# LN(x) statistics of a gated attention and feed-forward block: the joining of even and odd halves moved from VectorE to GpSimd, four tiles at once

**Profiler page.** One profiled execution on the slowest core, in us unless ns is written; L12 is line 12 of the kernel. 1 busy time (PEld: TensorE's weight loads), 2 busy tenths in 40 slices (PEclk: granted clock), 3 DMA queues, 4 the chain that ended last, 5 costly groups with the idle time before them and its releaser, 6 DMA issues.

```text
span 214.4 us, 2923 instructions
## 1 busy us (share of the span) xinstructions
PE 181.4 (85%) x1077; PEld 111.0 (52%) x1077; DVE 147.6 (69%) x268; ACT 112.1 (52%) x152; POOL 53.1 (25%) x92
## 2 busy tenths in 40 slices
PE   0480097647899999899899999999999999999994
PEld 0220096435776777344688744444764444484444
DVE  0799999997848599979994855798675561005623
ACT  2189888897777924249847965412104631212200
POOL 3178699492000000050008050001714000000000
PEclk9999999996999999999999999999999999999999
DMA  3999999000020240527980028876006884000752
GB/s 98 346 387 387 387 295 262 3 2 0 0 52 0 49 40 12 98 47 138 132 276 3 0 49 157 166 145 171 0 0 71 169 178 174 0 3 0 138 157 98
DMA packets 50416, 25.12 MB, mean 117 GB/s; under 512 B 43105, under 2 KB 43361, under 8 KB 50401
## 3 DMA queue, kind: packets, MB, share of 16 engines
q1 hardware_dynamic: 50112, 24.93, 47.1%
q10 hardware_dynamic: 290, 0.01, 0.1%
HBM read 11.57 MB, written 4.19 MB: 74 GB/s over the span
## 4 chain that ended last, share of the span: by engine, by line
PE 56%; DVE 18%; SPq 14%; ACT 5%; DMA 3%; issue 3%; DVEq 0%
PE prod L951 15%; PE prod L953 15%; PE prod L955 15%; SPq L273 6%; PE side L992 5%; DMA cx<-in_ctx 3%; PE side L1052 3%; SPq L246 2%; DVE cq L694 2%; DVE xq L694 2%; DVE cx L682 2%; PE prod L981 2%; SPq L242 2%; DVE xn L682 2%; SPq L250 1%
## 5 line engine op out<-in xcount | busy, mean ns | idle before, releaser
L951 PE MATMUL prod<-yT,W_hi 128*128 128x256 f16 (+1 forms) x96 | 29.6, 308 | 2.0 <-issue 0.9
L955 PE MATMUL prod<-yT,W_lo 128*128 128x256 f16 (+1 forms) x96 | 29.6, 308 | 0.0
L953 PE MATMUL prod<-yT,W_hi 128*128 128x256 f16 (+1 forms) x96 | 29.6, 308 | 0.0
L387 POOL TENSOR_TENSOR x<-x,tmask 128x512 f32<-128x512 f32 x16 | 19.9, 1272 | 38.6 <-DVE cq L694 38.5
L951 PE MATMUL prod<-UT_hi,zT 128*128 128x512 f16 (+1 forms) x64 | 23.8, 372 | 0.1
L953 PE MATMUL prod<-UT_lo,zT 128*128 128x512 f16 (+1 forms) x64 | 23.8, 372 | 0.0
L955 PE MATMUL prod<-UT_hi,zT 128*128 128x512 f16 (+1 forms) x64 | 23.8, 372 | 0.0
L951 PE MATMUL prod<-VT_hi,yT 128*128 128x512 f16 x56 | 21.2, 379 | 0.5 <-DVE x L703 0.5
L953 PE MATMUL prod<-VT_lo,yT 128*128 128x512 f16 x56 | 21.2, 379 | 0.0
L955 PE MATMUL prod<-VT_hi,yT 128*128 128x512 f16 x56 | 21.2, 379 | 0.0
L1052 PEld LDWEIGHTS side<-W,hT 128*128 128x128 f32 x128 | 19.7, 189 | 2.3 <-ACT hT L488 0.6
(11 more groups left out here) (144 smaller groups left out, 384.0 us busy)
## 6 DMA issues: line engine op xcount, KB each, us to landing
out<-x SPq DMA_DIRECT2D x15, 256.0 KB, 2.4
x<-in_x SPq DMA_DIRECT2D x6, 512.0 KB, 8.1
cx<-in_ctx SPq DMA_DIRECT2D x3, 1024.0 KB, 14.2
cx<-in_ctx SPq DMA_DIRECT2D x2, 512.0 KB, 9.5
hT<-in_L_ffn_W SPq DMA_DIRECT2D x1, 1024.0 KB, 13.2
x<-in_x SPq DMA_DIRECT2D x1, 1024.0 KB, 15.2
yT<-in_L_ffn_V SPq DMA_DIRECT2D x1, 1024.0 KB, 14.1
zT<-in_L_ffn_U SPq DMA_DIRECT2D x4, 256.0 KB, 9.5
```

Of the source, the lines that this page charges most:

```text
L387: g.tensor_tensor(xt, xt, tmask[:, b, :], ALU.add).then_inc(mask_added, 1)
L951: mm(dst, a_hi(c), m_hi(c), start=(c == 0), stop=False)
L953: mm(dst, a_hi(c), m_lo(c), start=False, stop=False)
L955: last = mm(dst, a_lo(c), m_hi(c), start=False, stop=(c == 3))
```

**Timings so far.**

| what | value |
|---|---|
| time, median of 3 (lowest, highest) | 214.81 us (214.59, 216.19) |
| the profiled execution: its time, its span | 216.21 us, 214.4 us |
| busy share over the span: PE, DVE, ACT, POOL | 85%, 69%, 52%, 25% |
| four bn_aggr of one batch (L623), e.g. at 24.44 us | 0.36 us; the next instruction begins 0.28 us after them |
| POOL's second batch of L365 to L372 | 12.69 to 15.56 us, right behind the first |
| xn of batch 2, written by ACT (L430) | 21.34 to 24.26 us |
| idle ACT before its scaling at 37.93 us (L459, for qscale of x) | 1.02 us |
| granted TensorE clock, mean | 0.992 |

**Computes.**

```python
def _layernorm(x, axis=-1, eps=1e-05):
    m = jnp.mean(x, axis=axis, keepdims=True)
    v = jnp.var(x, axis=axis, keepdims=True)
    return (x - m) / jnp.sqrt(v + eps)
...
# xattn: both operands quantized with one scale for the whole tensor, then batched matmul
def _fp8_quant_dequant(x):
    amax = jnp.max(jnp.abs(x))
    scale = FP8_E4M3_MAX / jnp.maximum(amax, EPS)
    q = jnp.clip(x * scale, -FP8_E4M3_MAX, FP8_E4M3_MAX).astype(jnp.float8_e4m3fn)
    return q.astype(jnp.float32) / scale
...
x = x + jnp.tanh(g_xattn[0]) * _L0_xattn_ref(_layernorm(x, axis=-1), ctx_2048, mask_Bx1xS2_ff0)
x = x + jnp.tanh(g_ffn[0]) * _L0_ffn_ref(_layernorm(x, axis=-1), L0_ffn_U, L0_ffn_V, L0_ffn_W1, L0_ffn_b1, L0_ffn_W2, L0_ffn_b2)
```

**Patch.** bn_aggr is dropped for LN(x), sixteen instructions on DVE. POOL instead reads the means and squared sums of both halves for all four tiles of a batch as 128x4 operands. With gap = mean0 - mean1 it computes 4*(variance + eps) = 4/D*(square0 + square1) + 4*eps + gap^2, and takes mean0 + mean1 as twice the mean; the factors go into the Newton step and the final -2. POOL's instructions for a batch go from 8 to 13. The semaphore moments_ready now counts each bn_stats, and POOL waits for all four of a batch. The second layer norm (LN of x after attention) keeps bn_aggr.

```diff
@@ -90,6 +90,9 @@
         newt = sb("newt", [P, T])
         pnewt = sb("pnewt", [P, T])
         pneg = sb("pneg", [P, T])
+        gap = sb("gap", [P, T])
+        var4 = sb("var4", [P, T])
+        mean2 = sb("mean2", [P, B, T])
         rstd = sb("rstd", [P, B + 1, T])
         nmr = sb("nmr", [P, B + 1, T])
         wsum = sb("wsum", [P, 3])
@@ -371,9 +374,27 @@
                 g.tensor_tensor(nmr[:, slot, :], mv[:, slot, :, 0], pneg[:, :], ALU.mult)
                 return g.tensor_scalar(rstd[:, slot, :], pneg[:, :], -1.0, 1.0, ALU.mult, ALU.mult)
 
+
+
             def norms(b):
-                pool.wait_ge(moments_ready, b + 1)
-                inverse_std(b).then_inc(ln_ready, 1)
+                pool.wait_ge(moments_ready, T * (b + 1))
+                mean0, mean1, square0, square1 = (bn[:, b, :, i] for i in (1, 4, 2, 5))
+                g.tensor_tensor(gap[:, :], mean0, mean1, ALU.subtract).then_inc(pool_done, 1)
+                g.tensor_tensor(var4[:, :], square0, square1, ALU.add).then_inc(pool_done, 1)
+                done[0] += 2
+                link(g.tensor_tensor(mean2[:, b, :], mean0, mean1, ALU.add))
+                g.tensor_tensor(gap[:, :], gap[:, :], gap[:, :], ALU.mult).then_inc(pool_done, 1)
+                done[0] += 1
+                link(g.tensor_scalar(var4[:, :], var4[:, :], 4.0 / D, 4 * LN_EPS, ALU.mult, ALU.add))
+                link(g.tensor_tensor(var4[:, :], var4[:, :], gap[:, :], ALU.add))
+                link(g.tensor_tensor(root[:, b, :], var4[:, :], minus_half[:, :], ALU.pow))
+                link(g.tensor_tensor(pnewt[:, :], root[:, b, :], root[:, b, :], ALU.mult))
+                link(g.tensor_tensor(pnewt[:, :], pnewt[:, :], var4[:, :], ALU.mult))
+                link(g.tensor_scalar(pnewt[:, :], pnewt[:, :], 0.5, -1.5, ALU.mult, ALU.add))
+                link(g.tensor_tensor(pneg[:, :], root[:, b, :], pnewt[:, :], ALU.mult))
+                g.tensor_tensor(nmr[:, b, :], mean2[:, b, :], pneg[:, :], ALU.mult).then_inc(pool_done, 1)
+                done[0] += 1
+                g.tensor_scalar(rstd[:, b, :], pneg[:, :], -2.0, 1.0, ALU.mult, ALU.mult).then_inc(ln_ready, 1)
 
             def norms1(b):
                 pool.wait_ge(moments1_ready, b)
@@ -617,11 +638,7 @@
                         dve.wait_ge(x_begun[b], 16)
                     else:
                         dve.wait_ge(x_loaded[b], 16)
-                    link(v.bn_stats(bn[:, b, t, :], x[:, b * T + t, :]))
-                for t in range(T):
-                    join(T - 1 - t)
-                    last = v.bn_aggr(mv[:, b, t, :], bn[:, b, t, :])
-                last.then_inc(moments_ready, 1)
+                    v.bn_stats(bn[:, b, t, :], x[:, b * T + t, :]).then_inc(moments_ready, 1)
 
             def x_max(b):
                 dve.wait_ge(xn_ready, b + 1)
```

**Predicted.** The last ctx load was taken to bound DVE's last ctx maximum before; POOL's added steps would make DVE reach it 0.9 to 1.6 us late, passed to the end: 214.8 + 1.5 = 216.3 us, range 215.0 to 217.6.

**Effect.** Run time went up by 0.93%.

| what | before | after |
|---|---|---|
| median of 12 executions (lowest to highest) | 214.67 us (214.57 to 216.21) | 216.72 us (216.41 to 218.27) |
| ratio, 95% interval | | 1.0093 (1.007 to 1.0117) |
| profiled execution: time, span | 216.21, 214.4 us | 218.27, 216.2 us |
| start of the last ctx maximum on DVE | 38.02 us | 39.84 us |

The change makes the kernel about 2.05 us slower: within 1% by the ratio, though the interval reaches past 1%. Ratios leave out executions more than 1.5% above the fastest of their kernel. The executions of both kernels fall in two groups 1.6 us apart (of before: nine at 214.6 to 214.8 us, three near 216.2), and both profiled executions belong to the upper one, so their traces can be compared with each other. Their spans differ by 1.8 us, and all of it is there when the last ctx maximum starts (38.02 to 39.84 us).

The account below looks back on a forecast made before the run.

Parts of the forecast that it names:

- DVE's freed time: Opening stage: 0.28 us of DVE freed per batch, about 1.1 us in all, ends in waiting for the last ctx load.
- POOL's additional time: POOL's statistics in the opening: about 1.04 us more per batch, 3.9 us per batch; rstd of batch 3 about 2.7 us late.
- Which wait carries the loss: Opening, DVE: xn of batch 3, written by ACT until 33.4 us, holds DVE's maximum of it until then instead of 32.4.
- The weight-scale steps escape POOL's mask additions: Opening, DVE: steps stretched to 1.13 us partly escape the mask additions; DVE reaches the last ctx maximum 0.9 to 1.6 us late.
- The strongest case named for a larger loss: Delayed weight-scale steps wait for both next POOL mask additions: last ctx maximum 2.8 us late, 217.6 us; slower by over 1%: 0.25.
- What happens behind the opening: After the last ctx maximum PE, ACT and DVE follow each other, passing the delay on; ctx scaling about 1.4 us late.

**Why the forecast of a small loss was right, and where it was off.**

**The main cause.** The change moves work from an engine that had to wait in any case to one that the others wait for. Statistics of a batch take 0.90 us more on POOL (first start of one batch to the next: 3.84 us instead of 2.94). POOL does batches 0, 1, a pair of mask additions and batch 2 without a gap, so xn of batch 2 starts 2.2 us late on ACT (21.34 to 23.53 us), the sum over V behind it too, PE spreads that sum, and DVE's weight scales start 1.99 us late (27.20 to 29.19). From there DVE runs without idle time into the last ctx maximum, at 39.84 us instead of 38.02; the 0.17 us between the two delays is what DVE had waited there before for a load. With the five POOL steps added to the kernel before and DVE left as it was, the stage from DVE's first bn_stats to that maximum grew from 32.39 to 35.08 us and the kernel took 1.0115 times as long. With all the new steps kept and POOL's mask additions moved behind the statistics of batches 2 and 3, the stage was back at 31.69 us, where the load bounds it; but that order also frees DVE's weight-scale steps of a hold that the kernel before pays, so the run with the added steps alone is the one that shows the cause.

**DVE's freed time is worth nothing: right.** The forecast said that 1.1 us freed on DVE would end in the wait for the last ctx load, which lands at 37.99 us, 0.03 us before the maximum started. With the joins alone dropped, DVE waited 0.56 us for that load and the kernel was no faster (ratio 1.0047, of which a part stays unexplained). With the joins kept and POOL's mask additions moved out of the way, DVE waited 1.85 us there and the kernel took 214.7 us against 214.67.

**POOL's additional time: nearly right in size.** Forecast were 1.04 us more per batch and 3.9 us from its first to its last instruction; the trace shows 1.02 us more ahead of the power and 3.88 us. But the next batch now starts 0.16 us behind rstd instead of 0.27, so from batch to batch it is only 0.90 us more. Four times 0.90, less 0.24 for the earlier start and less the 1.34 us of slack ahead of batch 3, makes 2.02 us, and rstd of batch 3 began 2.03 us late; forecast were 2.7.

**Which wait carries the loss: partly wrong.** The forecast put it on the normalized tiles of batch 3 (xn), which would come late enough to hold the maximum that DVE takes of them. That maximum started at 34.44 us with no wait at all; xn of batch 3 had been complete since 32.74. What carried it was the group of small steps for the weight scales, behind ACT's sum over V.

**The weight-scale steps escape POOL's mask additions: wrong.** POOL's additions of the mask had stretched two of DVE's weight-scale steps before, and the forecast took it that the delayed steps would partly slip past them. This is the step that made the forecast too small (DVE 0.9 to 1.6 us late; measured 1.82). DVE slipped by 1.99 us and POOL's mask additions by 2.03 (27.70 to 29.73), so the two 128x2 steps met them as before and took 1.17 and 1.11 us, against 1.13 and 1.12. With no mask addition beside them they took 0.17 and 0.15 us, and the stage was 1.39 us shorter, where the load ended it again. The strongest case named for a larger loss, both steps held by POOL's next two mask additions, is thus what happened, only with 1.82 us in place of the 2.8 us given for it; xn of batch 2 was complete 2.2 us late (24.26 to 26.46 us) where the forecast had 2.6. That the sum came near is in part luck: POOL's delay was put too high and the holds too low, and the two errors worked against each other.

On this hold the Trainium skill, page "SBUF — State Buffer", section "SBUF: two separate sides", says that a shared pair of ports is an exclusive lock for a whole instruction, between GpSimd operations on one side and, on the other, DVE operations in a 2-port mode or, against a GpSimd operation that reads SBUF, with two SBUF inputs. The traces agree: with the mask additions moved later, the scaling step of DVE with two inputs took 2.28 us instead of 1.22 when POOL's 4.08 us subtraction ran beside it, and it ended 1.1 us after the subtraction did. A 128x2 reciprocal between the two held steps was not held (0.17 us at 31.06 us), nor were the 128x1 steps of the kind that was held (0.15 us at 39.32 us, inside the same subtraction in the changed kernel). The Trainium skill, page "VectorE: DVE Perf Modes", section "Mode 2×_2P — use both read ports for one tensor", gives the 2-port mode to single-input operations in SBUF whose outermost non-unit dimension is even, or odd and equal for source and result; that would part the 128x2 steps from the 128x1 ones if it is the mode that counts, which no run here tried on other sizes.

**What happens behind the opening: right.** The delay passed to the end almost whole: 1.82 us at the last ctx maximum, 1.8 us in the span. ACT's first scaling of ctx started 1.80 us late, where 1.4 was forecast. The remaining 0.25 us of the measured 2.05 lies outside the span and was not forecast.

**What to carry to other kernels.**

Before work goes from a busy engine to an idle one, ask which of the two is waited for in that stage: POOL was busy for 25% of the kernel and yet had only 1.34 us of room in the stage that counts, while DVE looked full and had nothing to gain because a load ended at the same point. On POOL each dependent 128x4 step cost 0.28 us here and each independent one 0.15 us, so that five instructions more cost 0.90 us a batch. When two engines slip together, a collision between them slips along; recheck the order of the small, early-needed work against large independent work, here the mask additions, whose results were first read at 50.6 us.

**What the runs showed of the hardware.**

- **Two groups of times, 1.6 us apart.** In the profiled execution of the kernel before (216.21 us) PE's granted clock was 0.70 of 2.4 GHz on average from 50 to 55 us, so part of that stretch ran at the lower level of 1.2 GHz. PE had been idle for 1.29 us ahead of the four matmuls of L992 that begin at 49.53 us and took 1.89 us there. In the kernel with only POOL's order changed (214.73 us) the clock was 0.66 from 45 to 50 us and 1.00 from 50 to 55, the same four took 1.04 us, and the first W1 matmul began at 59.33 us instead of 60.86: 1.53 us, about the distance of the groups. There PE had been idle for 2.11 us up to 44.84 us ahead of the drop. Its matmuls of L992 at 47.32 us took 1.86 us instead of 1.02, yet the next four began at 49.63 us, against 49.53: in these two traces the drop cost little while PE waited for DVE, and its full time where PE led the chain. That the two groups as a whole are these two cases is argued from the traces, not shown for each execution, and the series with executions from 214.68 to 218.49 us had no two groups. The rows, of the kernel before first, then of the one in the new order:

```profile
49.53 1.89 PE L992 MATMUL side<-cq,xqT 128*128 128x512 f16 x4 [1.29 <-DVE cq L694]
```

```profile
49.63 1.04 PE L992 MATMUL side<-cq,xqT 128*128 128x512 f16 x4 [0.45 <-DVE cq L694]
```

- **A drop can open a wait elsewhere.** In the changed kernel with POOL's mask additions spread (215.44 us) the granted clock was also 0.66 from 35 to 40 us, after PE had been idle for 1.93 us up to 34.52 us. There PE's fp32 block of eight matmuls took 1.92 us instead of 1.05, and it stood ahead of the spread of the U sum for which DVE then waited 0.91 us:

```profile
35.97 1.92 PE L998 MATMUL prod<-z,yT 128*128 128x128 f32 x8
...
40.77 0.27 PE L981 MATMUL side<-ident,wsum 128*128 128x128 f32 x1
```

- **Time outside the span.** The time of an execution less its span was 1.8 us (medians 1.77 to 1.80) in the three kernels that keep the sixteen joins, whatever POOL did, and 2.02 to 2.10 us in the five that drop them. This is the 0.25 us by which the measured loss exceeds that of the span. What makes it was not tried and stays open.
